# Another order of early loads and weight splits in a fused attention and mixture-of-experts kernel

## The edit

The loads of wo and of the last half of wqk (pairs 4 to 7) go behind pair 0's copies and pair 1's copies respectively, and change places in `w_parts`; xt and gate follow the latter. `put` is cut in two, so that the first copies of both heads of pair 0 are issued ahead of the copies that need the k remainder. GpSimd makes pair 0's k remainder ahead of wv's split. The splits of wo and of the last half of wqk move between the exponentials of pair 0 on ScalarE and between their remainders on GpSimd. VectorE makes pair 1's k remainder, after waiting for that of pair 0, ahead of the second row of maxima. The split of the gate weights moves behind pair 1 on GpSimd.

```diff
-                   (wqk[:, SECOND:, :, 0, :], wqk[:, SECOND:, :, 1, :], raw_qk[:, SECOND:]),
-                   (wo[:, :, 0, :], wo[:, :, 1, :], raw_wo)]
+                   (wo[:, :, 0, :], wo[:, :, 1, :], raw_wo),
+                   (wqk[:, SECOND:, :, 0, :], wqk[:, SECOND:, :, 1, :], raw_qk[:, SECOND:])]
+        SPLIT_WO, SPLIT_REST = 4, 5
...
-                sp.wait_ge(s_wsp, len(w_parts))
+                sp.wait_ge(s_wsp, SPLIT_REST)
...
-            pe.wait_ge(s_wsp, 1 if u < FIRST else 3 if u < SECOND else 4)
+            pe.wait_ge(s_wsp, 1 if u < FIRST else 3 if u < SECOND else SPLIT_REST)
...
-            pe.wait_ge(s_wsp, len(w_parts))
+            pe.wait_ge(s_wsp, SPLIT_WO)
...
         def put(sp, u, h):
+            put_first(sp, u, h)
+            put_last(sp, u, h)
+
+        def put_first(sp, u, h):
             sp.wait_ge(s_ql, u + 1)
             sp.wait_ge(s_kh, u + 1)
...
+        def put_last(sp, u, h):
+            B = slice(HD, P)
+            src, par = HEAD_ROWS[h], u % 2
             sp.wait_ge(s_kl, u + 1)
             sp.dma_start(qk[B, par, h, 0:4:2].bitcast(F32), nat[src, par, 0:4:3].bitcast(F32)).then_inc(s_put[h][par], 16)
...
                 sp.dma_start(raw_qk[:, 0:FIRST], wqk_in[:, 0:FIRST]).then_inc(s_wr[0], 16)
+                sp.dma_start(bias[:, :], bias_in).then_inc(s_bias, 16)
                 sp.dma_start(raw_v, wv_in).then_inc(s_wr[1], 16)
-                sp.dma_start(bias[:, :], bias_in).then_inc(s_bias, 16)
                 sp.dma_start(raw_qk[:, FIRST:SECOND], wqk_in[:, FIRST:SECOND]).then_inc(s_wr[2], 16)
-                sp.dma_start(raw_qk[:, SECOND:], wqk_in[:, SECOND:]).then_inc(s_wr[3], 16)
+                for h in range(2):
+                    put_first(sp, 0, h)
+                for h in range(2):
+                    put_last(sp, 0, h)
+                sp.dma_start(raw_wo, wo_in).then_inc(s_wr[3], 16)
+                put(sp, 1, 0)
+                put(sp, 1, 1)
+                sp.dma_start(raw_qk[:, SECOND:], wqk_in[:, SECOND:]).then_inc(s_wr[4], 16)
                 sp.dma_start(yT[:, :], xt_in).then_inc(s_xt, 16)
-                sp.dma_start(raw_wo, wo_in).then_inc(s_wr[4], 16)
                 sp.dma_start(gate[:, :], gate_in).then_inc(s_gate, 16)
-                for u in range(2):
-                    put(sp, u, 0)
-                    put(sp, u, 1)
...
-                for n in range(2):
-                    weight_lo(pool, n)
+                weight_lo(pool, 0)
 
                 pool.wait_ge(s_kf, 1)
                 pool.tensor_tensor(nat[:, 0, 3], k_first, nat[:, 0, 2].bitcast(F32), ALU.subtract).then_inc(s_kl, 1)
-                for n in range(2, len(w_parts)):
-                    weight_lo(pool, n)
-                pool.wait_ge(s_gate, 16)
-                pool.tensor_copy(gsp[:, 0, :], gate[:, 0:NE]).then_inc(s_gs, 1)
-                pool.wait_ge(s_gs, 2)
-                pool.tensor_tensor(gsp[:, 1, :], gate[:, 0:NE], gsp[:, 0, :].bitcast(F32), ALU.subtract).then_inc(s_gs, 1)
+                weight_lo(pool, 1)
+                weight_lo(pool, 2)
                 for u in range(LAST):
                     for i in range(4):
                         if 4 * u + i not in LOW_VECTOR:
                             p_low(pool, u, i)
+                        if (u, i) == (0, 1):
+                            weight_lo(pool, 3)
+                    if u == 0:
+                        weight_lo(pool, 4)
+                    if u == 1:
+                        pool.wait_ge(s_gate, 16)
+                        pool.tensor_copy(gsp[:, 0, :], gate[:, 0:NE]).then_inc(s_gs, 1)
...
                 dve_lo(dve, 1, 0)
+                dve.wait_ge(s_kl, 1)
+                dve_lo(dve, 1, 1)
                 dve_mr(dve, 0, 1)
-                dve_lo(dve, 1, 1)
                 dve_vl(dve, 0)
...
                 weight_hi(act, 2)
-                weight_hi(act, 3)
                 for s in range(2):
                     act_hi(act, 1, s)
-                weight_hi(act, 4)
                 act_exp(act, 0, 0)
                 for i in range(VFIRST):
                     act_vh(act, i)
+                weight_hi(act, 3)
                 for i in range(1, 4):
                     act_exp(act, 0, i)
                 for s in (1, 0):
                     act_hi(act, 2, s)
+                weight_hi(act, 4)
                 act_exp(act, 1, 0)
```

More of the change, by code:

```diff
@@ L140, in build_program @@
         s_xt, s_bias, s_gate = sems("xt_in bias_in gate_in")
-        s_wr = sems("raw_qk_first_in raw_v_in raw_qk_second_in raw_qk_rest_in raw_wo_in")
+        s_wr = sems("raw_qk_first_in raw_v_in raw_qk_second_in raw_wo_in raw_qk_rest_in")
         s_cst, s_oz, s_sel, s_eps, s_stat, s_mv, s_lv, s_rstd, s_xn = sems("identity o_zeros selectors eps stats mean_var log_var rstd normalised")
@@ L748, in dve_tail @@
                 xT_low(dve, 2 + j)
+        HEAD_ROWS = (slice(0, HD), slice(HD, P))
         def put(sp, u, h):
+            put_first(sp, u, h)
+            put_last(sp, u, h)
+        def put_first(sp, u, h):
             sp.wait_ge(s_ql, u + 1)
@@ L755, in put @@
                 sp.wait_ge(s_sm, 4 * (u - 2) + 2 * h + 2)
-            A, B = slice(0, HD), slice(HD, P)
-            src, par = (A, B)[h], u % 2
+            A = slice(0, HD)
+            src, par = HEAD_ROWS[h], u % 2
             sp.dma_start(qk[A, par, h, 0:3].bitcast(F32), nat[src, par, 0:3].bitcast(F32)).then_inc(s_put[h][par], 16)
             sp.dma_start(k2[A, par, h].bitcast(F32), nat[src, par, 2].bitcast(F32)).then_inc(s_put[h][par], 16)
+        def put_last(sp, u, h):
+            B = slice(HD, P)
+            src, par = HEAD_ROWS[h], u % 2
             sp.wait_ge(s_kl, u + 1)
@@ L939, in _ @@
                             p_low(pool, u, i)
+                        if (u, i) == (0, 1):
[5 more added lines that the diff above has]
+                        pool.tensor_copy(gsp[:, 0, :], gate[:, 0:NE]).then_inc(s_gs, 1)
+                        pool.wait_ge(s_gs, 2)
+                        pool.tensor_tensor(gsp[:, 1, :], gate[:, 0:NE], gsp[:, 0, :].bitcast(F32), ALU.subtract).then_inc(s_gs, 1)
                     if u == LAST - 1:
```

## The computation

```python
h = layernorm(x)                                   # x: (8, 512, 128)
q, k, v = split(h @ W_qkv + b_qkv)                 # 16 heads of 64
a = softmax(q @ k.T / sqrt(64)) @ v                # each head, 512 x 512 scores
x = x + a @ W_out + b_out
h = layernorm(x)
logits = h @ gate_w.T                              # 8 experts, top 2 of logits + beta
c = sigmoid(logits of the two), scattered to 8 columns
x = x + sum_e c[e] * down_e(silu(gate_e(h)) * up_e(h)) + shared_expert(h)
```

## Where the time went without the edit

| what | value |
|---|---|
| time, median of 3 executions | 189.33 us (188.75 to 189.81) |
| span of the profiled execution (slowest core, 5) | 187.1 us |
| spans of the 8 cores | 184.0 to 187.1 us |
| busy: TensorE / weight loads | 91% / 67% |
| busy: VectorE / ScalarE / GpSimd | 69% / 66% / 59% |
| DMA queue of all loads and copies | 8000 packets, 19.06 MB, 42.6% of 16 engines' span |
| chain that ended last | TensorE 74%, DMA 8%, GpSimd 5%, ScalarE 5%, VectorE 4% |

### One profiled run, no edit

The page is one execution under the profiler, slowest core; times in us unless marked ns, Lnnn a source line. Parts: engine busy times, 40 slices in busy tenths (PEclk is TensorE's granted clock), DMA queues, the critical chain, the costliest instruction groups (busy, mean ns, idle before and its releaser), DMA issues.

```text
span 187.1 us, 3808 instructions; the slowest of 8 cores (184.0 to 187.1 us)
## 1 busy us (share of the span) xinstructions
PE 169.7 (91%) x1413; PEld 124.8 (67%) x1413; DVE 129.7 (69%) x254; ACT 123.8 (66%) x171; POOL 110.8 (59%) x71
## 2 busy tenths in 40 slices
PE   6771399999999999999999999897999989999992
PEld 6540285676767767766866876895987756666672
DVE  7377048776588588588588586858767587777774
ACT  3563169595895895896886896874455747576560
POOL 2295546744596596695695676966400656666620
PEclk9999579999999999999999999999999999999999
DMA  4999918179989971961962960000000000000001
GB/s 115 159 324 172 210 35 193 35 145 228 223 177 345 225 184 27 217 185 36 212 178 42 214 170 4 0 4 2 4 0 0 2 4 0 0 2 0 0 0 56
DMA packets 8018, 19.30 MB, mean 103 GB/s; under 512 B 1416, under 2 KB 1984, under 8 KB 8000
## 3 DMA queue, kind: packets, MB, share of 16 engines
q1 hardware_dynamic: 8000, 19.06, 42.6%
HBM read 6.18 MB, written 0.26 MB: 34 GB/s over the span
## 4 chain that ended last, share of the span: by engine, by line
PE 74%; DMA 8%; POOL 5%; ACT 5%; DVE 4%; issue 2%; SPq 1%; DVEq 0%; POOLq 0%; ACTq 0%
PE scores L360 8%; PE scores L361 7%; PE k_bank L332 5%; DMA qk<-nat 5%; PE o_bank L372 4%; PE scores L165 4%; PE scores L167 4%; PE scores L166 4%; PE o_bank L373 3%; PE o_bank L374 3%; DMA raw<-wv 3%; PE x_bank L332 3%; PE x_bank L831 2%; PE q_bank L165 2%; DVE prob L614 2%
## 5 line engine op out<-in xcount | busy, mean ns | idle before, releaser
L614 POOL TENSOR_TENSOR prob<-e,prob 128x1024 f16<-128x1024 f32 x29 | 62.0, 2145 | 32.2 <-ACT prob L608 32.2
L607 ACT ACTIVATE e<-scores 128x1024 f32<-128x1024 f32 x32 | 32.8, 1026 | 11.2 <-PE scores L361 10.6
L360 PE MATMUL scores<-qk 128*128 128x512 f32 (+1 forms) x72 | 28.4, 402 | 7.0 <-DMA qk<-nat 7.0
L964 POOL TENSOR_TENSOR e<-e,prob 128x512 f32<-128x512 f32 x14 | 20.7, 1482 | 21.6 <-ACT e L1135 11.1
L608 ACT ACTIVATE prob<-scores 128x1024 f16<-128x1024 f32 x32 | 32.8, 1025 | 0.0
L651 DVE TENSOR_REDUCE mx<-k_bank 128x1 f32<-128x512 f32 x26 | 17.9, 689 | 14.5 <-PE k_bank L332 14.3
L361 PE MATMUL scores<-qk 65*128 65x512 f32 (+1 forms) x72 | 26.6, 377 | 0.0
L372 PEld LDWEIGHTS o_bank<-v_hl,prob 128*128 128x128 f16 x224 | 20.5, 96 | 6.5 <-issue 6.2
L372 PE MATMUL o_bank<-v_hl,prob 128*128 128x65 f16 x224 | 23.6, 194 | 0.0
L373 PE MATMUL o_bank<-v_hl,prob 128*128 128x64 f16 x224 | 23.4, 195 | 0.0
L374 PE MATMUL o_bank<-v_hl,prob 128*128 128x65 f16 x224 | 23.3, 192 | 0.0
(11 more groups left out here) (211 smaller groups left out, 400.7 us busy)
## 6 DMA issues: line engine op xcount, KB each, us to landing
qk<-nat SPq DMA_DIRECT2D x16, 384.0 KB, 5.1
qk<-nat SPq DMA_DIRECT2D x16, 256.0 KB, 5.6
raw<-experts SPq DMA_DIRECT2D x9, 384.0 KB, 4.9
qk<-nat SPq DMA_DIRECT2D x16, 128.0 KB, 5.4
raw<-wqk SPq DMA_DIRECT2D x2, 256.0 KB, 6.6
raw<-wv SPq DMA_DIRECT2D x1, 512.0 KB, 6.2
raw<-wqk SPq DMA_DIRECT2D x1, 512.0 KB, 9.3
raw<-wo SPq DMA_DIRECT2D x1, 512.0 KB, 13.6
```

Of the source, the lines that this page charges most:

```text
L360: pe.matmul(dst, k1[:, u % 2, h, ts], q1[:, u % 2, h, qs], start=True, stop=False)
L607: act.activation(e32[:, i % 2, :], s_bank[i % 2][:, :], ACT.Exp, scale=SCALE)
L614: eng.tensor_tensor(prob_at(u, i, 1), by_tile(u, e32[:, i % 2, :]), prob_at(u, i, 0), ALU.subtract).then_inc(lows, 1)
L964: pool.tensor_tensor(sc[:, k], sl[:, k], cb[:, n % 2], ALU.mult).then_inc(m_sc, 1)
```

## Expected

The prediction took TensorE's wait for pair 0's q and k copies in the first 40 us as the bound. Gains of 3.0 (copies) and 1.0 (clock) less 0.3 (splits) made 3.7 us: 185.6 us, range 183.4 to 188.3.

## On the chip

New time over old: 1.0073, so slower.

The changed kernel took 190.54 us, median of 11 executions (189.91 to 191.72), against 189.33 us before: a ratio of 1.0073, with a 95% interval of 1.0047 to 1.0099. It is slower, by about 1.4 us. Now and then an execution runs in a slower state of the chip; ratios are taken from the fast executions alone, so they can differ a little from the quotient of two medians.

A forecast was written before the change was run, and what follows sets the result against it.

The forecast's parts named there:

- a start at 18.9 us: First scores of pair 0 on TensorE, then at 21.93 us, would start 3.0 us sooner, as their copies came earlier.
- The net of 768 KB: DMA queue ahead of pair 0's copies: 768 KB less, 3.5 to 4.9 us at 227 and 160 GB/s; 3.0 us booked.
- the first term: DMA queue: 1,280 KB of wqk, xt and wo loads would no longer stand in front of pair 0's copies.
- the second: DMA queue: head 1's first 512 KB would now stand ahead of head 0's last copy.
- The remainder: GpSimd: pair 0's k remainder, moved ahead of wv's 2.36 us split, was credited with about 0.6 us.
- The clock: TensorE, 22 to 26 us: work at granted clock 0.50 would be 2 us shorter at full clock; half, 1.0 us, booked.
- The splits: GpSimd and ScalarE, between first exponentials: two late 2.36 us splits mostly fit GpSimd's 3.28 us idle; 0.3 us loss booked.
- The named way to the other side: Late wqk load holds ScalarE before pair 1's exponentials, splits delay remainders 4.7 us: 190.4 us; slower overall given 0.06.

## Review

### Why the prediction was wrong

The prediction was 185.6 us, 2% faster; measured were 190.54 us, a ratio of 1.0073 (1.0047 to 1.0099), slower.

**The main cause.** The change issues the first two copies of head 1 ahead of head 0's last copy, and TensorE's first scores need all three of head 0. In the changed kernel's slowest core the k remainder was done at 15.90 us, but SyncE was still issuing head 1's copies (1.35 and 0.74 us) and came to head 0's last at 17.52 us; that landed 4.8 us later, and the scores started at 22.41 us after an idle 2.15 us. This core is one of four whose first weights arrive late, one in each pair of cores; on the late cores of the kernel before the same scores had started at 20.2 to 21.4 us. This order alone, put into the kernel before, made it slower by 1.0096 (1.0057 to 1.0135), and its late cores ended at a mean of 187.9 us, as in the changed kernel (185.0 before). With the loads as before and the splits changed, the ratio was 1.0103 (1.0062 to 1.0144) with the new order and 0.9988 (0.9954 to 1.0023) with the old.

**The step that failed: core 5 was taken for all cores.** The prediction read the chain of the slowest core of before, whose first scores started at 21.93 us after 6.99 us of waiting for a copy, and forecast a start at 18.9 us, 3.0 us sooner. On that core they started at 18.87 us, but not all cores had that gain to make. The four cores with early weights, core 5 among them, started at 19.47 us in the mean, against 20.23 before, and ended 0.9 us sooner. And in every profile taken one core of each pair has its first weights 1.3 to 3.5 us later than the other (5.94 us on core 5 and 8.42 us on core 4 in the profile of before, for example). On three of these four late cores the scores waited before only 0.44 to 0.45 us, for VectorE's row of maxima, so earlier copies had nothing to give there. The late cores ended at 185.0 us in the mean before and at 187.9 after, and the metric is the slowest core. The Trainium skill (HBM Reference, Specifications (TRN2)) says that the two cores of a pair share one HBM domain's bandwidth; the pattern of one late core in each pair, by 1.3 to 3.5 us, is compatible with it, but no run here shows the cause of the lateness.

**The net of 768 KB.** The prediction set 1,280 KB of loads (the last half of wqk, not the last third, with xt and wo) taken out of the queue against 512 KB of head 1 put in, and called the rest a gain of 3.0 us. On the late cores the loads had drained before the copies were issued: in the kernel before, the queue's share on all four was 0.00 in 14 to 15 us, and the first copy went out at 14.3 to 14.5 us, while core 5 had a share of 1.01 in 14 to 18 us. There the first term is nothing and the second is left, with SyncE's issue time: 1.5 us later in the mean (20.92 to 22.44 us). The Trainium skill (DMA: Bandwidth & Descriptors, Queues, rings and completion order) says that an engine consumes the descriptors of a queue in ring order. The runs agree: behind head 1's copies head 0's last one landed at 22.3 us, and with head 0's last copy alone put back ahead of head 1's the late cores no longer waited for a copy (0.44 to 0.45 us, for VectorE). On the early cores the term of the loads was too large: 1,280 KB are 5.8 to 8.2 us at the prediction's 227 and 160 GB/s, but with that copy put back the scores started at 17.17 us in the mean, so that the loads and the earlier k remainder together gave 3.1 us. Head 1's copies took 2.3 of them back (19.47 us), near the 2.3 to 3.3 us that 512 KB are at these rates. The remainder itself ended 0.6 us sooner on the early cores, as credited, and 0.3 us on the late ones.

**The clock.** The prediction booked 1.0 us of gain from a shorter stretch at half clock. On the early cores the clock still fell after a wait of 4.1 to 4.3 us (on two of the four it was 0.50 in 18 to 22 us), and the stretch from the first scores to the attention output took 25.9 us in the mean, against 26.0 before: no gain. On the slowest core it was 0.50 in 22 to 26 us, where a late core before had 1.00, that is 1.2 GHz where 2.4 GHz had been granted. On the late cores the same stretch took 1.5 us more in the mean; with 20 unused transposes put into the wait about 0.9 us of it came back by the records, while the scores started no earlier (22.56 us). The kernel's ratio was then 1.0012 (0.9967 to 1.0056), which does not settle it by itself. On the cores that decide, the term had the wrong sign: a loss of up to 1.5 us, of which the transposes put some 0.9 down to the clock, and not a gain of 1.0. The later start and the longer stretch, 1.5 us each, make up the 2.9 us by which the late cores ended later; what was lost up to the attention output carried to the end, as the prediction assumed.

**The splits.** They were booked at 0.3 us, since GpSimd had idle time there. Nothing speaks against it: alone, with the k remainder made earlier, they gave 0.9988 (0.9954 to 1.0023), no measurable difference, and 0.3 us would be 0.0016.

**The named way to the other side.** It was the late load of wqk holding ScalarE, at 190.4 us. The time is near the measured one by luck: in the changed kernel no engine waits for that load. The moved loads are the next limit, though, by other routes. With the order of pair 0's copies alone put back, the early cores started their scores at 16.5 to 18.0 us and then waited 2.6 to 3.9 us on ScalarE for wo, three of the late ones waited 1.3 to 1.9 us for pair 1's row of maxima, which SyncE issued behind three of the moved loads, and the kernel took 1.0188 (1.0147 to 1.0229). So the order of the copies is what binds in the changed kernel, but undoing it there uncovers a worse wait; only with both undone is the time as before.

### What to carry to other kernels

Where the slowest core counts, look at the stage on every core before costing it: cores that run the same program can be of two kinds, with different last waits, and a change that helps one kind can lose on the other. Where a consumer needs all copies of a group, a copy of the next group issued ahead of the group's last one costs its issue and its transfer; here that was 1.5 us on the cores that decide. When an edit opens a wait that another wait had hidden, undoing half of a change tells little by itself; take the parts singly and in pairs.

### What the runs showed of the hardware

A short wait can cost TensorE more than itself. On core 2 of the changed kernel TensorE fell idle at 20.26 us for 2.15 us; the granted clock was 1.00 up to 21.5 us and 0.50 from 22 to 28 us, with TensorE busy again from 22.41 us. With head 0's last copy put back ahead of head 1's, core 6 waited 1.6 us for a copy, and the granted clock was then 0.50 from 38 to 50 us, though TensorE's records show it busy for all of that time; the core ended at 192.1 us, against 186.4 us for core 2, which had a wait of 1.3 us at the same place and a clock of 1.00 from 32 to 52 us. Core 0 waited 1.9 us there, had 0.50 from 38 to 46 us and ended at 191.3 us. The Trainium skill (TensorE: Matmul & The Clock Gate, Part 1: The HAM clock gate) says that activity lifts the throttle. The rows of core 6 show no rise for 12 us of work, and no run here shows why.

The first 256 KB of weights, issued at 1.64 to 1.65 us on both kinds of core, were there by 5.5 to 7.2 us on one core of each pair and by 7.5 to 9.5 us on the other, in all seven profiles; within a pair the two were 1.3 to 3.5 us apart, and which core is the late one changes from profile to profile.
